# A state-space mixer: four of 32 input products per sequence on GpSimd instead of two

## What was changed

The apart steps are 8, 12, 15 and 19 instead of 10 and 16. The first row of B is loaded at k = 4 as before; each later one is loaded in the turn after the apart step before it (k = 9, 13 and 16).

```diff
-    APART = (10, 16)
+    APART = (8, 12, 15, 19)
...
                     if k == 4:
                         inputs_row(STEPS * b + APART[0])
-                    if k == APART[0] + 1:
-                        inputs_row(STEPS * b + APART[1])
+                    for at, then in zip(APART, APART[1:]):
+                        if k == at + 1:
+                            inputs_row(STEPS * b + then)
```

## The program it belongs to

```python
dt = softplus(dt_lr @ dt_proj_w.T + dt_proj_b)
A = -exp(A_log)
dA = exp(einsum('bld,dn->bldn', dt, A))
dBx = einsum('bld,bln->bldn', dt * x_conv, B_ssm)

def step(h, inp):
    a_t, bx_t, c_t = inp
    h = a_t * h + bx_t
    y_t = einsum('bdn,bn->bd', h, c_t)
    return (h, y_t)

y = ys + x_conv * D_param
return y * silu(z) @ out_proj_w.T
```

## Where the time went without the edit

| | |
|---|---|
| time, median of 3 runs | 2021.71 us (2021.53 to 2022.51) |
| the profiled execution: time / span | 2019.62 us / 2017.8 us |
| 1600 to 1710 us (inside the mixer): VectorE busy | 109.15 of 110 us |
| the same: GpSimd busy | 91.54 us |
| the same: TensorE / ScalarE busy | 93.69 / 57.98 us |
| 1480 to 1600 us (the first sequence): VectorE / GpSimd busy | 111.59 / 97.87 of 120 us |
| VectorE's idle time before scans that waited for a GpSimd product, 1500 to 1920 us | 2.6 us, once |

### One profiled run, no edit

One profiled execution on the slowest core, in us unless ns is written; L12 is line 12 of the kernel. 1 busy time (PEld: TensorE's weight loads), 2 busy tenths in 40 slices (PEclk: granted clock), 3 DMA queues, 4 the chain that ended last, 5 costly groups with the idle time before them and its releaser, 6 DMA issues. The chain is left out here.

```text
span 2017.8 us, 31804 instructions
## 1 busy us (share of the span) xinstructions
PE 1860.7 (92%) x10722; PEld 1122.3 (56%) x10722; DVE 1355.8 (67%) x1698; ACT 933.1 (46%) x1145; POOL 1296.6 (64%) x838
## 2 busy tenths in 40 slices
PE   7999999999999999999997999999569798988787
PEld 4555555555555555555554888887334353534346
DVE  5656666665666666666664344444389999999998
ACT  3454545454554545454544223322465646354334
POOL 4777777777768677777775222222067888878764
PEclk9999999999999999999999999999789999999899
DMA  2311010101010111111011121110334454344421
GB/s 98 114 35 53 26 52 26 52 31 47 31 47 31 47 36 42 37 41 49 29 63 57 54 84 73 52 57 5 116 114 159 148 177 146 145 153 173 159 104 63
DMA packets 50423, 152.65 MB, mean 76 GB/s; under 512 B 6466, under 2 KB 7234, under 8 KB 48964
## 3 DMA queue, kind: packets, MB, share of 16 engines
q1 hardware_dynamic: 50372, 152.01, 21.4%
HBM read 128.39 MB, written 23.59 MB: 75 GB/s over the span
## 5 line engine op out<-in xcount | busy, mean ns | idle before, releaser
L364 POOL TENSOR_TENSOR a_acc<-a_acc,a_e 128x1024 f32<-128x1024 f32 (+3 forms) x256 | 500.6, 1955 | 19.3 <-ACT a_e L433 2.6
L433 ACT ACTIVATE a_e<-a_bank 128x1024 f32<-128x1024 f32 (+3 forms) x384 | 339.1, 918 | 363.3 <-PE a_bank L504 182.4
L1671 POOL TENSOR_TENSOR m_hc<-m_hs,m_cs 128x1024 f32<-128x1024 f32 x128 | 301.5, 2369 | 132.2 <-DVE m_hs L2075 88.3
L571 PE MATMUL a_bank<-a_e,a_v 128*64 128x512 f32 (+3 forms) x1536 | 330.9, 551 | 0.2 <-ACT a_e L433 0.2
L364 POOL TENSOR_TENSOR a_acc<-a_e 128x1024 f32<-128x1024 f32 x64 | 153.6, 2400 | 260.6 <-ACT a_e L433 260.6
L651 DVE TENSOR_REDUCE a_part<-a_bank 128x2 f32<-128x1024 f32 (+3 forms) x256 | 249.8, 1018 | 63.4 <-PE a_bank L525 53.1
L2075 DVE TENSOR_TENSOR_SCAN m_hs<-m_pa,m_pb 128x1024 f32<-128x1024 f32 x120 | 274.1, 2284 | 7.9 <-issue 2.4
L651 DVE TENSOR_REDUCE a_nmc<-a_bank 128x2 f32<-128x1024 f32 x128 | 156.5, 1224 | 142.1 <-PE a_bank L525 142.0
L1929 PE MATMUL m_py<-m_hc,m_idf 128*128 128x512 f32 x512 | 245.5, 605 | 0.0
L1708 ACT ACTIVATE m_pa<-m_dt,m_av 128x1024 f32<-128x1024 f32 x120 | 135.1, 1144 | 109.6 <-DVE m_hs L2075 109.5
L833 POOL TENSOR_SCALAR f_ah<-f_act 128x512 fp32r<-128x512 f32 x96 | 68.5, 713 | 160.3 <-ACT f_act L905 138.1
(11 more groups left out here) (216 smaller groups left out, 3362.2 us busy)
## 6 DMA issues: line engine op xcount, KB each, us to landing
m_cs<-readout_rows SPq DMA_DIRECT2D x128, 512.0 KB, 3.6
a_xb<-in_xT SPq DMA_DIRECT2D x32, 512.0 KB, 4.1
attended<-a_ots SPq DMA_DIRECT2D x64, 256.0 KB, 2.0
f_ot<-attended SPq DMA_DIRECT2D x8, 2048.0 KB, 7.8
a_w<-in_wpk SPq DMA_DIRECT2D x32, 257.0 KB, 2.7
m_ex<-input_rows SPq DMA_DIRECT2D x8, 512.0 KB, 4.7
a_e<-in_xT SPq DMA_DIRECT2D x4, 512.0 KB, 8.2
f_xt<-in_x_tok SPq DMA_DIRECT2D x8, 256.0 KB, 7.7
```

The source lines that it names most:

```text
L364: pool.tensor_tensor(acc[:, c, :, lo:BANK], before[:, :, lo:BANK], e[:, slot, :, lo:BANK], ALU.add).then_inc(add_done, 1)
L433: act.activation(e[:, slot, :, lo:BANK], ps[:, at, :, lo:BANK], ACT.Exp).then_inc(s_free, 1)
L571: m = pe.matmul(po[h * DK:(h + 1) * DK, lo:BANK], v[:, slot, j, h * DK:(h + 1) * DK], e[:, exp_no(0, c, j) % ESLOTS, h, lo:BANK], start=(j ...
L1671: pool.tensor_tensor(hc[:, s % HC, :], hs[:, s % HS, :], cs[:, s % CS, :], ALU.mult).then_inc(hc_done, 1)
```

## Measured

Change in run time: +1.2%.

| | before | changed |
|---|---|---|
| time, median | 2022.06 us (2021.53 to 2022.51, 4 runs) | 2045.03 us (2043.07 to 2048.31, 4 runs) |
| ratio to before | | 1.0115, 95% interval 1.0098 to 1.0133 |
| profiled execution: time / span | 2019.62 / 2017.8 us | 2045.5 / 2043.5 us |
| from VectorE's product of step 2 of sequence 0 to the end | 2017.8 - 1479.59 = 538.2 us | 2043.5 - 1479.88 = 563.6 us |

The change costs 23 us. The last line of the table leaves out the stages ahead of the mixer, which drift by some us from kernel to kernel: from that product on the kernel became 25.4 us longer. It is more than 23 because the profiled execution of the kernel before (2019.62 us) was 2.4 us faster than its median.

What follows compares the result with a forecast made beforehand. VectorE was taken to set the mixer's pace, with a serial one-buffer loop added. Waits less the products moved, 9.1 + 3.1 + 3.1 + 2.3 - 9.7, gave plus 7.9 us: 2029.6 us, range 2023 to 2034.

Steps and rivals of the forecast that it cites:

- Eight products leave VectorE, 9.7 us off the path: Mixer: two more input products per sequence leave VectorE, 8 x 1.21 = 9.7 us, all on the path.
- The loop of one buffer makes the scan of step 15 wait: Sequences 1 and 2: refill loop about 9.9 us against 6.9 of VectorE work, scan 15 waits about 3; last sequence about 2.3.
- Sequence 0 waits 2.4, 4.2 and 5.5 us at steps 8, 12 and 15: Sequence 0, without normalising as filler and with GpSimd already late: waits of 12.1 us against 3.0 before, plus 9.1.
- The row for step 19 comes just in time: Mixer, step 19: its row of B arrives just in time; no wait for it in the sum.
- The 4.94 us of normalising are filler that lets GpSimd catch up: Sequences 1 and 2: 4.94 us of normalising on VectorE ahead of scan 12 lets GpSimd catch up.

## Looking back

### Why the prediction was wrong

The forecast was 2029.6 us (2023 to 2034), 7.9 us slower; measured were 2045.03, 23 slower. The direction was right; two of its steps failed.

A sequence of the mixer is 32 steps. Each ends in a scan on VectorE and a product of its result on GpSimd, the read-out. In the steps called apart (10 and 16 before, 8, 12, 15 and 19 now) GpSimd also does the input product ahead of the scan, on a row of B that a DMA brings into the one buffer `ex`.

**Main cause of the outcome.** VectorE waits for GpSimd's products: 28.5 us against 2.6 before. With one buffer, the row of B for an apart step is loaded only after the scan of the apart step before it, and SyncE issued it behind a wait for GpSimd's read-out of that scan. Two runs show it: with a second row buffer, and the same GpSimd work, 3.8 us of the waits were left and the kernel took 2017.21 us; with one buffer, but the row issued ahead of the read-out row, 6.1 us were left and it took 2023.93 us. GpSimd's amount of work was not the cause of these waits.

**Second cause.** The 32 normalising operations, eight in each of the four sequences, grew from 16.8 to 27.2 us (10.4 us more), since GpSimd works beside those of three sequences. With the input product of step 12, the one just ahead of them, back on VectorE they took 13.8 us and the kernel 2010.02; with that of step 15 back instead, 27.1 us and 2035.48. The place alone is not all of it: the kernel before with its first product at step 12 in place of 10 took 19.8 us for them, and sixteen products with the rows in time 23.6 us.

Point by point:

- *Eight products leave VectorE, 9.7 us off the path.* Right: their group went from 145.0 to 135.3 us, and with most of the waits removed by a second buffer the time fell below that of before.
- *The loop of one buffer makes the scan of step 15 wait, since two usual steps (6.9 us) cannot hide about 9.9 us.* The mechanism was right, the size low. From issue to the start of the product it took 5.93 us in sequence 0 (1530.36 to 1536.29) and 5.8 in sequence 1 (1659.68 to 1665.46), where 4.6 was put: the shortest landing of the kernel before, in place of one from a stretch with other transfers in it. Step 15 then waited 4.19, 4.16 and 3.75 us in sequences 1 to 3, where 3.1, 3.1 and 2.3 were forecast.
- *Sequence 0 waits 2.4, 4.2 and 5.5 us at steps 8, 12 and 15.* Measured: 2.41, 4.57 and 6.55. The first is as forecast; the other two were forecast 0.4 and 1.0 us too short, as from issue to product it took 5.0 and 5.9 us, not 4.6.
- *The row for step 19 comes just in time.* This step failed: it was missed by 0.71 us in sequence 1 and 2.19 in sequence 3. All waits together: 28.5 us, against 20.6 forecast.
- *The 4.94 us of normalising are filler that lets GpSimd catch up.* This step failed, and it is the larger miss. The normalising is not of fixed length: it took 8.36, 8.32 and 8.34 us, as GpSimd caught up inside it with a product and two read-outs. These 10.4 us stood in no term of the sum.

The two misses, 28.5 - 20.6 = 7.9 us of waits and 10.4 us of normalising, make 18.3 us; the span from VectorE's product of step 2 on grew 25.4 - 7.9 = 17.5 us more than forecast.

What the traces show of the hold-up is this. With no GpSimd operation beside them the eight operations took 2.13 us. In the changed kernel three of the eight lasted as long as a GpSimd operation (the longest of all sequences 2.485 us), and five, with GpSimd idle, ran in 1.35 us. In each kernel and each of the three sequences the normalising ended 1.1 to 1.9 us after GpSimd's last operation. In sequence 1 it took 3.92, 4.94, 5.92, 7.39 and 8.36 us where GpSimd worked for 2.0, 3.3, 4.3, 5.5 and 7.0 us of it (step 12 back on VectorE; the kernel before; its first product at step 12; two row buffers; the changed kernel). So the growth follows how long GpSimd's work runs into it.

The Trainium skill, SBUF — State Buffer, section "Who interferes with whom", has the rule: VectorE in a mode that uses both its SBUF ports, such as `tensor_scalar` can enter, shares a port pair with GpSimd, and "Whoever issues first gets the shared pair for the whole instruction; the other fully blocks". By that rule GpSimd operations cost the normalising their own length where they run beside it, and the traces agree (from 2.0 to 7.0 us of such work, the time of the normalising less that of the work stayed between 1.4 and 1.9 us). The same section says that a VectorE instruction with at most one SBUF input and outside those modes does not contend; here too the trace agrees, as the products that read PSUM stayed at 1208 ns while GpSimd was busy beside them. That the port is what holds the operations, and not something else that GpSimd's operations bring, was not tried by itself: no run here did the normalising in a form that would leave the pair alone.

### What to carry to other kernels

When work moves to a helper engine through one buffer, write down the whole loop that refills it, with every wait that the issuing engine's program puts ahead of the load; an order of two issues was worth 21 us here. A stretch of work that seems to hide another engine's backlog has to be looked at operation by operation. In the kernel before, the mean of the normalising operations (594 ns) was well above the shortest (333 ns), a sign that they were already being held up, and more GpSimd work beside them made them longer. Put the moved pieces where neither a reload nor such a stretch is near: three products at steps 8, 15 and 19 gave 2010.02 us, four at 8, 12, 15 and 19 gave 2045.03.

### What the runs showed of the hardware

A small VectorE `tensor_scalar` of 128x128 took 333 ns alone (eight in a row 2.13 us) and up to 2.485 us beside a GpSimd operation in the changed kernel. There just one got through between two GpSimd operations back to back; with two row buffers none did in sequence 1, and one operation lasted 5.597 us. The scans (2285 ns against 2284) and the products that read PSUM (1208 against 1208) kept their durations. A row of 4 KB broadcast to 128 partitions (512 KB) landed in 4.6 to 6.1 us in the kernel before and in 4.7 to 6.6 in the changed one; with the row issued ahead of the read-out row the shortest was 3.6 us.
